# Inverse softmax row sums: turned on VectorE, spread through DRAM and multiplied in by GpSimd instead of on TensorE

## The edit

The units `rT` and `rB` are gone from TensorE, and with them VectorE's copy of `rT`, its multiplication of `oT`, the split of the inverse into a high and a low part, and the constant `pick`. In their place, for each half: VectorE turns the inverse sums in blocks of 32x32 (`nc.vector.transpose`), SyncE issues four small transfers of the turned sums to a DRAM buffer and four that read it back, each row repeated over 32 partitions (64 KB each), and GpSimd multiplies the 128x512 half of `oT` by the result. The output projection waits for that product. `plan()` no longer makes its ticks from a pattern per eight ticks, but lists the tick of each part of each remaining side unit. In the loop's waits, `wait_apart` is in places written as a plain wait followed by the same increment.

```diff
 def plan():
 
-    orders = {}
-    orders[0] = [(("q", 1), 1), (("o", 0), 0), (("o", 1), 0), (("rT", 1), 9), (("rB", 1), 13), (("k", 0), 0),
-                 (("o", 2), 0), (("vT", 0), 0), (("v", 0), 0), (("o", 3), 0), (("k", 1), 0), (("o", 4), 0),
-                 (("vT", 1), 0), (("v", 1), 0), (("o", 5), 0), (("q", 0), 0), (("rT", 0), 46), (("rB", 0), 48),
-                 (("o", 6), 0), (("o", 7), 0)]
-    orders[1] = [(("q", 1), 0), (("rT", 1), 9), (("rB", 1), 13), (("k", 0), 0), (("vT", 0), 0), (("v", 0), 0),
-                 (("k", 1), 0), (("rT", 0), 42), (("q", 0), 44), (("rB", 0), 0), (("vT", 1), 0), (("v", 1), 0)]
-    orders[2] = orders[1]
-    orders[3] = [(("q", 1), 0), (("hT", 0), 0), (("hT", 1), 0), (("hT", 2), 0), (("hT", 3), 0), (("rT", 1), 0),
-                 (("k", 0), 0), (("hT", 4), 0), (("hT", 5), 0), (("hT", 6), 0), (("hT", 7), 0), (("rB", 1), 0),
-                 (("k", 1), 0), (("vT", 0), 0), (("v", 0), 0), (("rT", 0), 0), (("q", 0), 0), (("rB", 0), 0),
-                 (("vT", 1), 0), (("v", 1), 0)]
-    at_tick = {0: (0, 1, 0, 0, 0, 2, 1, 1), 1: (1, 1, 0, 1, 0, 0, 1, 1), 2: (1, 1, 0, 1, 0, 0, 1, 1),
-               3: (1, 1, 1, 1, 1, 0, 1, 1)}
-    at_tick[0] = (2, 1, 2, 2, 1, 0, 2, 2)
+    tables = {
+        0: {("q", 1): (0, 1, 1, 1), ("o", 0): (3, 3, 4, 4), ("o", 1): (7, 7, 9, 9), ("o", 2): (11, 11, 12, 13),
+            ("k", 0): (15, 15, 16, 16), ("vT", 0): (19, 19, 19, 21), ("v", 0): (22,), ("o", 3): (25, 25, 26, 27),
+            ("k", 1): (29, 29, 31, 32), ("o", 4): (34, 34, 35, 37), ("vT", 1): (40, 40, 41, 41), ("v", 1): (42,),
+            ("o", 5): (44, 46, 46, 47), ("q", 0): (48, 48, 49, 50), ("o", 6): (52, 54, 54, 55),
+            ("o", 7): (57, 58, 58, 59)},
+        1: {("q", 1): (0, 3, 8, 8), ("k", 0): (11, 15, 19, 19), ("vT", 0): (23, 25, 27, 30), ("v", 0): (32,),
+            ("k", 1): (34, 35, 39, 39), ("q", 0): (47, 49, 51, 51), ("vT", 1): (55, 55, 57, 59), ("v", 1): (62,)},
+        3: {("q", 1): (1, 1, 2, 3), ("hT", 0): (5,), ("hT", 1): (8,), ("hT", 2): (10,), ("hT", 3): (12,),
+            ("k", 0): (16, 18, 18, 19), ("hT", 4): (22,), ("hT", 5): (24,), ("vT", 0): (26, 27, 28, 30),
+            ("hT", 6): (31,), ("v", 0): (32,), ("hT", 7): (35,), ("k", 1): (38, 39, 40, 41),
+            ("q", 0): (47, 48, 49, 49), ("vT", 1): (51, 51, 54, 55), ("v", 1): (59,)}}
+    tables[2] = tables[1]
...
     parts = []
     for g in range(G):
-        tick, left = 0, at_tick[g][0]
-        for unit, soonest in orders[g]:
-            count = 1 if unit[0] in SMALL else 4
-            if tick < soonest:
-                tick, left = soonest, at_tick[g][soonest % 8]
-            for p in range(count):
-                while left == 0:
-                    tick += 1
-                    left = at_tick[g][tick % 8]
-                parts.append((g * SLOTS + tick, g, unit, p, p == count - 1))
-                left -= 1
-            tick += GAP[g] if unit[0] == "o" else 2
-            left = at_tick[g][tick % 8]
-        assert tick <= SLOTS + 1, (g, tick)
+        for unit, ticks in sorted(tables[g].items(), key=lambda kv: kv[1][0]):
+            for p, tick in enumerate(ticks):
+                parts.append((g * SLOTS + tick, g, unit, p, p == len(ticks) - 1))
     return parts
...
-END = [("o", t) for t in range(4)] + [("rT", 1), ("rB", 1)] + [("o", t) for t in range(4, T)]
+END = [("o", t) for t in range(T)]
...
-    tuple((G - 1) * SLOTS + (14, 17, 20, 25)[t - 4] + n for n in (0, 1, 3)) for t in range(4, T)]
-INVERT_STEPS = 5
+    tuple((G - 1) * SLOTS + (15, 18, 22, 27)[t - 4] + n for n in (0, 1, 3)) for t in range(4, T)]
+INVERT_AT = {0: (36, 37, 38, 39), 1: (4, 5, 6, 7)}
+WRITE_AT = {0: 41, 1: 9}
+SPREAD_AT = {0: 46, 1: 16}
+SCALE_AT = {0: 54, 1: 30}
...
+        r_dram = nc.dram_tensor("r_rows", (2, 4 * J, P), F32, kind="Internal").ap()
...
+        def half_ready(b, tick, first, table):
+
+            g, group_tick = tick // SLOTS, tick % SLOTS
+            halves = []
+            if group_tick == table[0]:
+                halves.append((g, 0, (b * G + g) * 2))
+            if group_tick == table[1] and not (first and g == 0):
+                halves.append(((g - 1) % G, 1, (b * G + g) * 2 - 1))
+            return halves
...
+            def write_rows(c, h):
+
+                sp.wait_ge(r_ready, h + 1)
+                apart(sp, h + 1)
+                wait_apart(sp, r_spread, h * 16 * J)
+                for n in range(P // 32):
+                    sp.dma_start(r_dram[c][:, n * 32:(n + 1) * 32], rinv_rows[n * 32:n * 32 + 16, :]
+                                 ).then_inc(r_written, 16)
+
+            def spread_rows(c, h):
+
+                sp.wait_ge(r_written, (h + 1) * 16 * 4)
+                apart(sp, (h + 1) * 16)
+                wait_apart(sp, o_scaled, h)
+                for j in range(J):
+                    rows = r_dram[c].rearrange("(t j) q -> j t q", j=J)[j]
+                    sp.dma_start(spread[j * HD:(j + 1) * HD, :, :],
+                                 rows.unsqueeze(0).to_broadcast([HD, 4, P])).then_inc(r_spread, 16)
...
+                    for _, c, h in half_ready(b, tick, first, WRITE_AT):
+                        write_rows(c, h)
+                    for _, c, h in half_ready(b, tick, first, SPREAD_AT):
+                        spread_rows(c, h)
...
+                write_rows(1, B * G * 2 - 1)
+                spread_rows(1, B * G * 2 - 1)
...
-                elif kind == "rT":
-                    wait(pe, r_ready, b * G * 2 + g * 2 + c + 1)
-                    last = nc.tensor.transpose(bank[0:32, 0:P], rinv_parts[:, :].bitcast(F32), ident[:, :])
-                elif kind == "rB":
-                    for i in range(4):
-                        last = nc.tensor.matmul(bank[:, i * P:(i + 1) * P], pick[:, i, :], rT[:, :],
-                                                start=True, stop=True)
                 elif kind == "o":
                     if p == 0 and c == 0:
                         wait(pe, wo_loaded, 16)
+                    if p == 0:
+                        wait(pe, o_scaled, b * G * 2 - 1 + c // 4)
...
                 for unit in END:
 
 
-                    behind = unit[1] % 4 if unit[0] == "o" else 4 if unit == ("rT", 1) else 0
-                    for p in range(4 if unit[0] == "o" else 1):
-                        side_part(B - 1, G - 1, unit, p, unit[0] != "o" or p == 3, end_index(unit),
-                                  bank=end_bank(unit), behind=behind)
-
-            wait(pe, pick_set, 1)
+                    for p in range(4):
+                        side_part(B, 0, unit, p, p == 3, end_index(unit), bank=end_bank(unit), behind=unit[1] % 4)
...
-                elif kind == "rT":
-                    dve.wait_ge(side_computed, index + 1)
-                    nc.vector.tensor_copy(rT[:, :], bank[0:32, 0:P]).then_inc(side_retired, 1)
-                elif kind == "rB":
-                    dve.wait_ge(side_computed, index + 1)
-                    dve.wait_ge(o_brought, (b * G + g) * 2 + c + 1)
-                    o_half = oT[:, g % G, c * D:(c + 1) * D]
-                    nc.vector.tensor_tensor(o_half, bank[:, :], o_half, ALU.mult).then_inc(side_retired, 1)
...
-            def invert(b, g, c, transposed, step):
-
-
-                half_index = (b * G + g) * 2 + c
+            def invert(g, c, h, step):
+
+
                 cols = slice(16 * c, 16 * c + 16)
-                rinv_hi = rinv_parts[:, 0:16]
-                rinv_lo = rinv_parts[:, 16:32]
-                rinv = rinv_lo.bitcast(F32)
                 if step > 0:
-                    dve.wait_ge(r_step, half_index * 5 + 1 + step)
+                    dve.wait_ge(r_step, h * 4 + 1 + step)
+                    apart(dve, h * 3 + 1 + step)
                 if step == 0:
-                    dve.wait_ge(exp_done, (b * G + g) * T * J + 16 * (c + 1))
-                    wait(dve, side_computed, transposed)
-                    nc.vector.reciprocal(rinv, row_sum[:, g % 2, cols]).then_inc(r_step, 1)
+                    dve.wait_ge(exp_done, (h + 1) * 16)
+                    apart(dve, (h + 1) * 16)
+                    wait_apart(dve, r_ready, h)
+                    nc.vector.reciprocal(rinv[:, 0:16], row_sum[:, g % 2, cols]).then_inc(r_step, 1)
                     nc.vector.tensor_scalar(keep[:, :], neg_max[:, g % 2, cols], 0.0, None,
                                             ALU.not_equal).then_inc(r_step, 1)
                 if step == 1:
@@ -791,13 +797,15 @@
                     nc.vector.scalar_tensor_tensor(keep[:, :], row_sum[:, g % 2, cols], float(N), keep[:, :],
                                                    ALU.is_lt, ALU.max).then_inc(r_step, 1)
                 if step == 2:
-                    nc.vector.tensor_tensor(rinv, rinv, keep[:, :], ALU.mult).then_inc(r_step, 1)
+                    nc.vector.tensor_tensor(rinv[:, 0:16], rinv[:, 0:16], keep[:, :], ALU.mult).then_inc(r_step, 1)
                 if step == 3:
```

(146 more changed lines are left out.)

## The computation

```python
h = jnp.maximum(_layernorm(x), 0.0)
q, k, v = (split_heads(h @ W.T) for W in (Wq, Wk, Wv))      # (8, 16, 1024, 32)
a = jnp.einsum('bhnd,bhmd->bhnm', q, k) * 512 ** -0.5 + (adj + adj)[:, None]
row_nonzero = jnp.any(a != 0, axis=-1, keepdims=True)
a = jnp.where(row_nonzero, a, -jnp.inf)
p = jax.nn.softmax(a, axis=-1)
p = jnp.where(jnp.isnan(p), 0.0, p)
o = jnp.einsum('bhnm,bhmd->bhnd', p, v)                     # divided by the row sums last in the kernel
return x + o.transpose(0, 2, 1, 3).reshape(8, 1024, 512) @ Wo.T
```

## Baseline

| | |
|---|---|
| time, median of three runs | 2965.27 us |
| the profiled execution's own time | 2964.05 us |
| its span in the profile | 2962.2 us |
| TensorE matmuls (PE) busy | 2847.3 us, 96% |
| TensorE weight loads (PEld) busy | 2274.6 us, 77% |
| VectorE (DVE) busy | 1979.7 us, 67% |
| ScalarE (ACT) busy | 2088.7 us, 71% |
| GpSimd (POOL) busy | 392.2 us, 13% |
| granted TensorE clock, mean | 0.996 of full speed |
| DMA, mean | 96 GB/s |

### Its profile

One profiled execution on the slowest core, in us unless ns is written; L12 is line 12 of the kernel. 1 busy time (PEld: TensorE's weight loads), 2 busy tenths in 40 slices (PEclk: granted clock), 3 DMA queues, 4 the chain that ended last, 5 costly groups with the idle time before them and its releaser, 6 DMA issues.

```text
span 2962.2 us, 85189 instructions
## 1 busy us (share of the span) xinstructions
PE 2847.3 (96%) x30272; PEld 2274.6 (77%) x30272; DVE 1979.7 (67%) x3601; ACT 2088.7 (71%) x3716; POOL 392.2 (13%) x492
## 2 busy tenths in 40 slices
PE   6999999999999999999999999999999999999998
PEld 5888777887778877788777887778777787777875
DVE  5667766777566775677756776567765677656774
ACT  4777766777667775677756777667775677757774
POOL 1101300113001130001200022001220012200000
PEclk9999999999999999999999999999999999999999
DMA  7432432324332243333432334422343223432321
GB/s 240 130 83 74 121 111 80 85 73 119 113 86 78 74 119 114 84 79 82 114 111 80 78 85 112 117 78 72 92 132 98 76 71 94 137 88 58 80 66 44
DMA packets 235501, 283.41 MB, mean 96 GB/s; under 512 B 38544, under 2 KB 133904, under 8 KB 234288
## 3 DMA queue, kind: packets, MB, share of 16 engines
q1 hardware_dynamic: 235056, 277.63, 33.8%
HBM read 120.19 MB, written 23.07 MB: 48 GB/s over the span
## 4 chain that ended last, share of the span: by engine, by line
PE 79%; issue 8%; ACT 5%; SPq 4%; POOL 2%; DVE 2%; DMA 1%; ACTq 0%; DVEq 0%; POOLq 0%
PE blockT L532 23%; PE side L498 16%; PE o_acc L548 15%; PE scores L573 15%; PE side L514 6%; SPq L357 3%; ACT probs L693 2%; PE side L509 1%; ACT probsT L658 1%; PE scores L514 1%; POOL hT_lo L943 1%; PE side L502 1%; ACT v_sb L650 1%; ACT raw L644 1%; DMA q_stack<-part_lo 0%
## 5 line engine op out<-in xcount | busy, mean ns | idle before, releaser
L851 DVE CUSTOM_DVE_ANT_0 scores<-scores,adj_sb 128x1024 f32<-128x1024 f32 x1024 | 1259.1, 1230 | 792.7 <-PE scores L573 779.7
L693 ACT ACTIVATE probs<-scores,neg_max 128x1024 f32<-128x1024 f32 x1024 | 1143.4, 1117 | 192.2 <-DVE neg_max L851 150.5
L532 PEld LDWEIGHTS blockT<-ident,probs 128*128 128x128 f32 x8192 | 978.8, 141 | 273.9 <-issue 61.8
L532 PE MATMUL blockT<-ident,probs 128*128 128x128 f32 x8192 | 1178.8, 274 | 7.4 <-ACT probsT L658 4.5
L658 ACT ACTIVATE probsT<-blockT 128x512 f32<-128x512 f32 x1280 | 762.6, 600 | 559.6 <-PE blockT L532 535.5
L573 PE MATMUL scores<-k_stack,q_stack 128*128 128x512 f32 x2048 | 728.5, 437 | 36.1 <-ACT probs L693 27.7
L498 PE MATMUL side<-hT_hi,w_part 128*128 128x512 f32 x1488 | 638.3, 434 | 5.0 <-DVE rT L753 3.6
L861 DVE COPY probsT<-blockT 128x512 f32<-128x512 f32 x768 | 526.5, 686 | 116.8 <-PE blockT L532 98.8
L548 PE MATMUL o_acc<-probsT,v_sb 128*32 128x128 f32 x16384 | 501.1, 274 | 0.2 <-ACT probsT L658 0.2
L548 PEld LDWEIGHTS o_acc<-probsT,v_sb 128*32 128x32 f32 x16384 | 432.3, 110 | 43.6 <-issue 43.0
L573 PEld LDWEIGHTS scores<-k_stack,q_stack 128*128 128x128 f32 x2048 | 335.8, 189 | 164.6 <-issue 71.8
(11 more groups left out here) (66 smaller groups left out, 859.3 us busy)
## 6 DMA issues: line engine op xcount, KB each, us to landing
xbuf<-in_x SPq DMA_DIRECT2D x128, 256.0 KB, 3.3
adj_sb<-in_adj SPq DMA_DIRECT2D x64, 512.0 KB, 4.5
k_stack<-part_hi SPq DMA_DIRECT2D x504, 64.0 KB, 2.0
k_stack<-part_lo SPq DMA_DIRECT2D x504, 64.0 KB, 2.0
q_stack<-part_hi SPq DMA_DIRECT2D x504, 64.0 KB, 2.0
q_stack<-part_lo SPq DMA_DIRECT2D x504, 64.0 KB, 2.0
out<-xbuf SPq DMA_DIRECT2D x64, 256.0 KB, 2.0
w_part<-wk_split SPq DMA_DIRECT2D x31, 512.0 KB, 5.0
```

The lines of the kernel that those rows point to most:

```text
L532: last = nc.tensor.transpose(blockT[:, half_of, n * P:(n + 1) * P], probs[:, step % RING, mi * P:(mi + 1) * P], ident[:, :])
L693: nc.scalar.activation(probs[:, s % RING, :], scores[:, s % 2, :], ACT.Exp, bias=neg_max[:, g % 2, t * J + j:t * J + j + 1], scale=-1.0, a ...
L851: nc.vector.tensor_tensor_reduce(out=scores[:, s % 2, :], in0=scores[:, s % 2, :], in1=adj_sb[:, t, :], scale=-2.0, scalar=BIG, op0=ALU.ad ...
```

## Measured

The kernel after takes 2875.19 us (median of four runs, 2873.88 to 2875.66), against 2963.76 us of the kernel before in the same comparison (2960.63 to 2967.25): 88.6 us less, a ratio of 0.97 with a 95% interval of 0.9683 to 0.9717. About twice the forecast 47 us were won.

The account below looks back on a forecast made before the run. TensorE was taken to bound the kernel: 0.85 to 1.02 us a half over 64 halves, 54 to 65 us, discounted to about 43 to 52 us, other terms counted as nothing. Forecast 2918 us, 47 us less, range 2898 to 2942 us.

Parts of the forecast that it names:

- The flat discount for the chain's share outside TensorE: Over all halves: 21% of the chain is not PE, so 54 to 65 us becomes about 43 to 52 us.
- The new path is hidden: DRAM transfers, with at least 7 us per step, and GpSimd's multiplication, 82 us in all, stay off the path.
- The feared delay of the stacking transfers by SyncE: SyncE's in-order queue: more issues and waits delay q and k stacking 1.2 us a half, 77 us lost, about 2980 us.

## Afterwards

### Why the prediction was too small

Side units are small pieces of TensorE work that stand between the scores at fixed ticks. A half is four row tiles of a group of heads, 64 of them in all; rT is the unit that turned a half's inverse sums on TensorE, rB the one that spread them.

**What bounds the kernel: right, but not everywhere.** The prediction said that TensorE's stream bounds the kernel and that a side unit taken away shortens it by its own length. A row tile without side units has, as an estimate from the pieces of the chain, only 7.4 us of TensorE's work and yet takes 8.52 us, in part because scores in it wait for ScalarE's exponential (0.44 us before one pair in the trace). Some of the side work put there is free: four parts of 0.70 us, 2.8 us of work, made that tile 2.0 us longer.

**The worth of the removed work: too high.** The sum had 0.85 to 1.02 us a half (rB 0.59 us, 0.15 us for a longer turned block behind it, rT 0.11 to 0.28 us), 54 to 65 us. With every other side unit kept on its old tick, the new way took 2925.4 us against 2967.7 us: 42.3 us, or 0.66 us a half. In the second group a tile that lost only rB became 0.62 us shorter (11.39 to 10.77 us), one that lost both 0.73 us (9.25 to 8.52 us), and one that lost only rT stayed at 10.37 us. So there rB was worth its own 0.59 us, and rT and the 0.15 us little or nothing. The flat discount for the chain's share outside TensorE brought the figure to 43 to 52 us, near what was measured, but for another reason than the one given.

**The new ticks: this is the step that failed.** The prediction said that the new list of ticks and the bank claims that fall away are worth a little more or less, and counted them as nothing. They are worth 46.3 us, over half of the result: 2925.4 us on the old ticks is 42.3 us under its kernel before, on the new ones 88.6 us. With the old ticks put back in only the second and third of the four groups of heads, the kernel took 2910.6 us, 35.7 us more than the kernel after. The old list left one row tile in eight of those groups with nothing but the two removed units in it, and had three to four parts in the others. The new one puts four parts into the empty tile, which takes 10.53 us in place of 8.52 us: 2.0 us for 2.8 us of work. The other seven tiles together, with four parts fewer, fall by 4.0 us; one of them falls from 10.37 to 9.04 us, and another, with the same three parts at other ticks, from 9.72 to 9.17 us. By the estimate of TensorE's work, 77 us a group, that takes the gaps of a group from some 4 us to some 2 us.

**Why the ticks pay only together with the removal.** With the same new ticks, but the sums still turned and spread on TensorE, the kernel took 2964.3 us, 3.4 us less than before. On these ticks the two units cost 85.2 us, 1.33 us a half. Equal matmul work without a place in the shared bank cost only 38.3 us (2913.2 us against 2963.5 us before, 50.3 us of the 88.6 us kept). The other 46.9 us go with what that work brings as a unit in the one side bank: waits for its inputs and for the bank, and VectorE's copy and multiplication. Between the traces of these two kernels 31.9 of 45.3 us are time in which TensorE stood still. In one place the transpose of the sums was over in 0.27 us, VectorE could copy it only after its 1.23 us on the scores, and the next projection started after 0.67 us of idle TensorE. With three of the four spreading matmuls left out but the claims kept, the kernel was still at 2937.2 us.

**So the main cause, in one sentence:** 88.6 us = 42.3 us for the two units gone from TensorE's bound stream, and 46.3 us because the ticks of the remaining units could be laid into TensorE's gaps once neither those units' matmuls nor their waits for VectorE and the side bank stood between them.

**The new path is hidden: right.** GpSimd's multiplication was estimated at 1282 ns and took 1284 ns. Without the writes, the spreading and the multiplications the kernel took 2873.9 us, and its ratio of 0.9691 (0.967 to 0.9711) can't be told from 0.97 (0.9683 to 0.9717). The feared delay of the stacking transfers by SyncE did not come: its queue's share of the chain stayed 4%.

The Trainium skill, in "VectorE: DVE Perf Modes", section "The three transpose paths", says that VectorE turns only blocks of 32x32, each by itself. The kernel is written for that: what the blocks leave undone, putting four of them side by side, is done by the four small writes to DRAM. The trace has the turn of 128x32 at 201 ns; no run here shows its blocks one by one.

**What stays open.** The rT and rB of the old way on the new ticks stood where free ticks were found; better places may exist, so 46.9 us is the cost of these claims at these places. It is spread unevenly: of the 5.9 us a graph that the traces show for it, 4.4 us lie in the first and fourth group, and in a tile of the second that held both units it was nothing. How much of it is the wait for the bank and how much VectorE's own work, 49.8 us more of it, was not separated, nor was VectorE's part in the 42.3 us. How much of the ticks' gain comes from the number of parts in a tile and how much from their place within it was not separated either. In one tile of the fourth group the new way on the old ticks took 0.6 us longer than the kernel before, which nothing here explains; that tile varies by as much between graphs.

### What to carry to other kernels

When small work leaves a bound engine, count beside its length what it claims: a small unit in a single shared buffer that another engine must empty can wait for that engine's current instruction too. Here that and the other engine's work came, as a mean over 64 halves, to 0.73 us on top of 0.60 us of matmul work, though in some places to nothing. And read a bound stream tile by tile, timed on the bound engine itself: a tile that takes 8.52 us with 7.4 us of work in it has room, here for 0.8 of 2.8 us of work moved there. So a change of schedule beside a change of work is a term of its own, to be sized from such gaps and not set to zero.

### What was not expected of the hardware

A write of 2 KB to DRAM, 16 rows of 128 bytes, landed in 1.4 us, and a read of 64 KB that repeats four rows over 32 partitions in 2.3 us, little more than a 64 KB transfer within SBUF. From the transfers of the kernel after (KB each, us from issue to landing):

```profile
k_stack<-part_hi SPq DMA_DIRECT2D x504, 64.0 KB, 2.0
...
spread<-r_rows SPq DMA_DIRECT2D x256, 64.0 KB, 2.3
...
r_rows<-rinv_rows SPq DMA_DIRECT2D x256, 2.0 KB, 1.4
```

The Trainium skill, in "DMA: Bandwidth & Descriptors", section "Anatomy of one DMA — SWDGE (gpsimd) path", gives about 2.0 us of fixed cost for a transfer that GpSimd issues and calls HBM, the chip's DRAM, the heaviest target. The transfers here are issued by SyncE, and their 1.4 us to DRAM are less; for them the measurement decides.
